# A four-layer graph network: norm roots for two graphs at once, and the last layer's mask, slope and results on other engines

## The diff under test

- `Norm.root` takes two graphs in one run: one sum and one power on two columns, then one shift instruction for each graph. It runs in every second slot. The norm has six buffers, and results come one slot later.
- In the last layer the mask (in bf16) is added on TensorE, by a matmul with the identity into the bank that then takes the turned column. The slope is one ScalarE instruction (`Prelu`) that reads that bank and adds the other column as bias. VectorE makes the row maximum from it, and also the scaled `wh`, which ScalarE made before. The normed rows of the odd graphs come from GpSimd.
- The gate of layer 0 multiplies and adds in one GpSimd instruction for each graph in place of two for a pair.

```diff
+        for i in range(2):
+            g = 2 * m + i
+            last = nc.gpsimd.tensor_scalar(gate[:, i, :], gate[:, i, :], self.row_lambda[:, g:g + 1], self.row_uniform[:, g:g + 1], ALU.mult, ALU.add)
+        last.then_inc(self.gate_done, 1)
...
-    DEPTH = 4
+    DEPTH = 6
...
+    def root(self, pool, last, count, shifted=True):
+
+        nc, first = self.nc, (last - count + 1) % self.DEPTH
+        columns = slice(first, first + count)
+        pool.wait_ge(self.var_done, last + 1)
+        nc.gpsimd.tensor_scalar(self.veps[:, columns], self.mv[:, columns, 1], 1.0, LN_EPS, ALU.mult, ALU.add)
         pool.drain()
-        root = nc.gpsimd.tensor_tensor(self.rstd[i][:], self.veps[i][:], self.sh.minus_half[:], ALU.pow)
+        root = nc.gpsimd.tensor_tensor(self.rstd[:, columns], self.veps[:, columns], self.sh.minus_half[:, 0:count], ALU.pow)
         if not shifted:
             root.then_inc(self.rstd_done, 1)
             return
         pool.drain()
-        nc.gpsimd.tensor_tensor(self.shift[i][:], self.mv[i][:, 0:1], self.rstd[i][:], ALU.mult)
-        pool.drain()
-        nc.gpsimd.tensor_tensor(self.shift[i][:], self.shift[i][:], self.sh.minus_one[:], ALU.mult).then_inc(self.rstd_done, 1)
+        for i in range(first, first + count):
+            nc.gpsimd.tensor_scalar(self.shift[:, i:i + 1], self.mv[:, i, 0:1], self.rstd[:, i:i + 1], -1.0, ALU.mult,
+                                    ALU.mult).then_inc(self.rstd_done, 1)
...
-        if there(g - 2):
-            self.norm.root(pool, self.FIRST + g - 2)
+        if there(g - 2) and g % 2 == 1:
+            self.norm.root(pool, self.FIRST + g - 2, 2)
...
-        if there(g - 4):
-            self.norm.result(act, n - 4)
+        if there(g - 5):
+            self.norm.result(act, n - 5)
...
-            self.norm.root(pool, n - 4)
+        if there(g - 4) and g % 2 == 1:
+            self.norm.root(pool, n - 4, 2)
...
-        if there(g - 5):
-            self.norm.result(act, n - 5)
+        if there(g - 6):
+            self.norm.result(act, n - 6)
...
+                sp.wait_ge(self.norm.ln_done, self.FIRST + first // 2 + 1)
+                if count == 2:
+                    sp.wait_ge(self.odd_done, first // 2 + 1)
...
         nc, n, norm = self.nc, self.FIRST + g, self.norm
         if there(g - 4):
-            norm.root(pool, n - 4, shifted=g - 4 < G - 1)
+            old = g - 4
+            if old >= G - 2:
+                norm.root(pool, n - 4, 1, shifted=old < G - 1)
+            elif old % 2 == 1:
+                norm.root(pool, n - 4, 2)
+        if there(g - 5) and g - 5 < G - 1 and g % 2 == 0:
+            i, old = (n - 5) % Norm.DEPTH, g - 5
+            pool.drain()
+            nc.gpsimd.tensor_scalar(self.sh.x[:, old, :], norm.y[i][:], norm.rstd[:, i:i + 1], norm.shift[:, i:i + 1], ALU.mult,
+                                    ALU.add).then_inc(self.odd_done, 1)
         if there(g - 2):
             old = g - 2
             pool.wait_ge(self.eh_done, old + 1)
-            norm.free(pool, n - 2)
+            if old < Norm.DEPTH:
+                norm.free(pool, n - 2)
+            elif old % 2 == 0:
+                pool.wait_ge(norm.ln_done, self.FIRST + (old - Norm.DEPTH) // 2 + 1)
+            else:
+                pool.wait_ge(self.odd_done, (old - Norm.DEPTH) // 2 + 1)
             if old == 0:
                 pool.wait_ge(norm.y_done, n - 2)
@@ -1327,16 +1345,16 @@
     def scalar(self, act, g):
         nc, n, p = self.nc, self.FIRST + g, g % 2
-        if there(g - 5) and g - 5 < G - 1:
-            self.norm.result(act, n - 5)
+        if there(g - 6) and p == 0:
+            self.norm.result(act, n - 6)
         if there(g) and p == 0:
             self.feed.copy_hi(act, n // 2 + 1)
-        if there(g - 1):
-            old = g - 1
-            act.wait_ge(self.weight_done, old + 1)
-
-            wait(act, self.h_done, old - 1)
-            nc.scalar.mul(self.wh[old % 2], self.ps_w[old % 4][:, 0:D], self.weight[old % 2][:]).then_inc(self.wh_sb, 1)
+        if there(g):
+            act.wait_ge(self.s_turned, g + 1)
+
+            wait(act, self.e_done, g - 1)
+            nc.scalar.activation(self.leaky[p][:], self.ps_s[:, 0:N], ACT.Prelu, bias=self.s_col[p][:, 1:2],
+                                 alpha=self.SLOPE).then_inc(self.leaky_done, 1)
         if there(g - 2):
             act.wait_ge(self.pos_done, g - 1)
@@ -1354,32 +1372,21 @@
     def vector(self, dve, chain, g):
         nc, n, p, norm, old = self.nc, self.FIRST + g, g % 2, self.norm, g - 1
         if there(g):
-            if g == 0:
-                dve.wait_ge(self.sh.penalty_done, PENALTY_RUNS)
-            dve.wait_ge(self.s_turned, g + 1)
-            nc.vector.scalar_tensor_tensor(out=self.logit[:], in0=self.ps_s[:, 0:N], scalar=self.s_col[p][:, 1:2], in1=self.penalty[:, g, :],
-                                           op0=ALU.add, op1=ALU.add).then_inc(self.logit_done, 1)
+            dve.wait_ge(self.leaky_done, g + 1)
+            nc.vector.tensor_reduce(self.negmax[p][:], self.leaky[p][:], op=ALU.max, axis=AX.X, negate=True).then_inc(self.max_done, 1)
         if there(old):
             dve.wait_ge(self.e_done, old + 1)
-            inverse = chain.mark(nc.vector.reciprocal(self.r_sum[:], self.e_sum[old % 2][:]))
-        if there(g):
-            dve.wait_ge(self.logit_done, g + 1)
-            slope = chain.mark(nc.vector.scalar_tensor_tensor(out=self.leaky[p][:], in0=self.logit[:], scalar=self.SLOPE, in1=self.logit[:],
-                                                              op0=ALU.mult, op1=ALU.max))
-        if there(old):
-            chain.settle(inverse)
-
-            wait(dve, self.wh_sb, old - 1)
-            nc.vector.tensor_tensor(self.weight[old % 2][:], self.r_sum[:], self.w.scale[:, 0:1], ALU.mult).then_inc(self.weight_done, 1)
+            chain.link(nc.vector.reciprocal(self.r_sum[:], self.e_sum[old % 2][:]))
+
+            wait(dve, self.h_done, old - 1)
+            nc.vector.tensor_scalar(self.wh[old % 2], self.ps_w[old % 4][:, 0:D], self.r_sum[:], self.w.scale[:, 0:1], ALU.mult,
+                                    ALU.mult).then_inc(self.wh_sb, 1)
         if there(g - 2):
             dve.wait_ge(self.h_done, g - 1)
             wait(dve, norm.y_done, n - 2 - 1)
             nc.vector.scalar_tensor_tensor(out=self.pos[p], in0=self.ps_h[p][:, 0:D], scalar=0.0, in1=self.sh.x[:, g - 2, :],
                                            op0=ALU.max, op1=ALU.add).then_inc(self.pos_done, 1)
-        if there(g):
-            chain.settle(slope)
-            nc.vector.tensor_reduce(self.negmax[p][:], self.leaky[p][:], op=ALU.max, axis=AX.X, negate=True).then_inc(self.max_done, 1)
         if there(g - 3):
             statistics = norm.statistics(dve, chain, n - 3)
         if there(g + 1):
@@ -1413,9 +1420,12 @@
             if g + 1 == 0:
                 pe.wait_ge(before.e_done, G)
-            wait(pe, self.logit_done, g + 1)
+                pe.wait_ge(self.sh.penalty_done, PENALTY_RUNS)
+            wait(pe, self.leaky_done, g + 1)
+            nc.tensor.matmul(self.ps_s[:, 0:N], self.ident[:], self.penalty[:, g + 1, :], start=True, stop=False)
             pe.wait_ge(self.s_done, g + 2)
-            nc.tensor.transpose(self.ps_s[:, 0:N], self.s_col[1 - p][:, 0:1].to_broadcast([N, N]), self.sh.ident[:]).then_inc(self.s_turned, 1)
+            nc.tensor.matmul(self.ps_s[:, 0:N], self.s_col[1 - p][:, 0:1].to_broadcast([N, N]), self.sh.ident[:],
+                             start=False, stop=True).then_inc(self.s_turned, 1)
     def project(self, pe, g):
         halves = self.feed.graph(pe, self.FIRST + g)
```

More of the change, by code:

```diff
@@ L160, in __init__ @@
         self.ident = mem.sb("ident", [128, 128])
-        self.minus_half, self.minus_one, self.eps = (mem.sb(x, [128, 1]) for x in ("minus_half", "minus_one", "eps"))
+        self.minus_half = mem.sb("minus_half", [128, 2])
         self.banks = [mem.ctx.enter_context(nc.psum_tensor(f"bank{i}", [128, BANK], F32)) for i in range(8)]
@@ L295, in constants @@
         nc.gpsimd.memset(sh.ident[:], 0.0).then_inc(sh.consts_made, 1)
-        nc.gpsimd.memset(sh.minus_one[:], -1.0).then_inc(sh.consts_made, 1)
-        nc.gpsimd.memset(sh.eps[:], LN_EPS).then_inc(sh.consts_made, 1)
         nc.gpsimd.memset(sh.minus_half[:], -0.5).then_inc(sh.consts_made, 1)
-        pool.wait_ge(sh.consts_made, 4)
+        pool.wait_ge(sh.consts_made, 2)
         nc.gpsimd.affine_select(out=sh.ident[:], in_=sh.ident[:], compare_op=ALU.not_equal, fill=1.0, base=0,
@@ L324, in make_gate @@
         gate = self.gate[p][:]
-        table = lambda t: t[:, 2 * m:2 * m + 2].unsqueeze(2).to_broadcast([N, 2, N])
         nc.gpsimd.tensor_tensor(gate, self.exp_adj[:], self.sh.adj[:, 2 * m:2 * m + 2, :], ALU.add)
@@ L329, in make_gate @@
         pool.drain()
-        nc.gpsimd.tensor_tensor(gate, gate, table(self.row_lambda), ALU.mult)
-        pool.drain()
```

(41 more changed lines are left out.)

## The program it belongs to

```python
x = _layernorm(x + _L0_gnn_ref(...))      # attention with 8 heads
x = _layernorm(x + _L1_gnn_ref(...))      # mean over neighbours, relu
x = _layernorm(x + _L2_gnn_ref(...))      # K = 3 diffusion steps
x = _layernorm(x + _L3_gnn_ref(x, adj, L3_gnn_W, L3_gnn_a), axis=-1)

def _layernorm(x, axis=-1, eps=1e-05):
    m = jnp.mean(x, axis=axis, keepdims=True)
    v = jnp.var(x, axis=axis, keepdims=True)
    return (x - m) / jnp.sqrt(v + eps)

def _L3_gnn_ref(hidden_state, adjacent_matrix, W, a):   # ALPHA 0.2, NEG_INF -9e15
    Wh = jnp.einsum('bsi,io->bso', hidden_state, W)
    Wh1 = Wh @ a[:OUT_F, :]
    Wh2 = Wh @ a[OUT_F:, :]
    e = Wh1 + jnp.swapaxes(Wh2, 1, 2)
    e = jax.nn.leaky_relu(e, negative_slope=ALPHA)
    attention = jnp.where(adjacent_matrix > 0.5, e, NEG_INF)
    attention = jax.nn.softmax(attention, axis=1)
    h_prime = jnp.einsum('bst,bto->bso', attention, Wh)
    return jax.nn.elu(h_prime)
```

## Where the time went without the edit

| | |
|---|---|
| median of three runs | 314.14 us (313.93 to 336.89) |
| profiled execution | 313.03 us, span of its slowest core 311.2 us |
| busy share of the span | PE 87%, DVE 81%, ACT 71%, POOL 45% |
| 185 to 205 us (layer 2), of 20 us | PE 20.00, DVE 18.49, ACT 14.41, POOL 13.29 |
| 280 to 290 us (layer 3), of 10 us | PE 7.67, DVE 9.24, ACT 9.50, POOL 7.94 |
| L870, upper f16 half of a pair of graphs, ACT | 583 ns each, 24 of them |
| L1364, reciprocal in layer 3, DVE | 154 ns each |
| L825, normed rows of one graph, ACT | 595 ns each, 47 of them |
| L813, norm root of one graph, POOL | 550 ns each, 48 of them |

### Profiler output for the unedited kernel

One profiled execution on the slowest core, in us unless ns is written; L12 is line 12 of the kernel. 1 busy time (PEld: TensorE's weight loads), 2 busy tenths in 40 slices (PEclk: granted clock), 3 DMA queues, 4 the chain that ended last, 5 costly groups with the idle time before them and its releaser, 6 DMA issues.

```text
span 311.2 us, 6560 instructions; the slowest of 8 cores (308.2 to 311.2 us)
## 1 busy us (share of the span) xinstructions
PE 271.8 (87%) x1972; PEld 197.8 (64%) x1972; DVE 250.9 (81%) x821; ACT 219.6 (71%) x645; POOL 140.9 (45%) x309
## 2 busy tenths in 40 slices
PE   7575999999999899999968999998999995687750
PEld 7354778777887677877746766665777673555420
DVE  2678879889898998889888599985888887899972
ACT  2156887778678586865867357788898985589983
POOL 1006050320506224050353646657677774378775
PEclk9779999999999999999999999999999999889985
DMA  7999980000000000000000000000000000001111
GB/s 175 221 313 266 277 243 13 0 2 2 2 0 3 0 3 3 0 2 0 3 0 1 2 0 0 3 1 0 3 0 3 1 0 2 1 35 36 68 67 70
DMA packets 5827, 14.19 MB, mean 46 GB/s; under 512 B 800, under 2 KB 1952, under 8 KB 5408
## 3 DMA queue, kind: packets, MB, share of 16 engines
q1 hardware_dynamic: 5792, 13.77, 15.6%
HBM read 11.67 MB, written 2.10 MB: 44 GB/s over the span
## 4 chain that ended last, share of the span: by engine, by line
PE 36%; DVE 29%; POOLq 12%; issue 9%; ACT 8%; POOL 3%; DMA 2%; SPq 0%; DVEq 0%
PE bank L86 19%; DVE a_prob L519 8%; ACT a_prob L392 6%; POOLq L817 5%; POOLq L812 5%; PE bank L719 3%; DVE a_negmax L507 3%; PE bank L1228 2%; PE bank L1234 2%; PE bank L692 2%; DVE a_weight L515 2%; POOLq L819 2%; DMA a_w_raw<-in_w_qkv 2%; PE bank L681 2%; PE bank L705 2%
## 5 line engine op out<-in xcount | busy, mean ns | idle before, releaser
L392 ACT ACTIVATE a_prob<-bank,a_negmax 128x128 f32<-128x128 f32 x128 | 45.1, 378 | 21.4 <-DVE a_negmax L507 21.4
L326 POOL TENSOR_TENSOR a_gate<-a_exp_adj,s_adj 128x256 f32<-128x256 f32 x8 | 6.3, 790 | 83.9 <-ACT a_exp_adj L386 61.2
L86 PE MATMUL bank<-a_xt_hi,a_w_hi 128*128 128x256 f16 x128 | 36.3, 284 | 3.9 <-DVE a_w_lo L564 3.9
L519 DVE SCALAR_TENSOR_TENSOR a_prob<-a_prob,a_weight,a_gate 128x128 f32<-128x128 f32 x128 | 37.9, 358 | 1.1
L86 PE MATMUL bank<-a_xt_lo,a_w_hi 128*128 128x256 f16 x128 | 36.1, 282 | 0.0
L86 PE MATMUL bank<-a_xt_hi,a_w_lo 128*128 128x256 f16 x128 | 36.1, 282 | 0.0
L719 PE MATMUL bank<-a_w_out,a_ctx_t 128*128 128x256 f32 x128 | 30.8, 383 | 0.0
L813 POOL TENSOR_TENSOR n_rstd<-n_veps,s_minus_half 128x1 f32<-128x1 f32 x48 | 26.4, 550 | 7.1 <-issue 0.4
L825 ACT ACTIVATE s_x<-n_y,n_shift,n_rstd 128x256 f32<-128x256 f32 x47 | 27.8, 595 | 2.5 <-POOL n_shift L820 2.5
L392 ACT ACTIVATION_READ_ACCUMULATOR a_prob<-bank,a_negmax 128x1 f32 x128 | 27.8, 217 | 0.0
L338 POOL TENSOR_TENSOR a_rstd<-a_veps,s_minus_half 128x1 f32<-128x1 f32 x16 | 9.8, 614 | 37.9 <-DVE a_veps L534 37.9
(11 more groups left out here) (192 smaller groups left out, 842.8 us busy)
## 6 DMA issues: line engine op xcount, KB each, us to landing
a_xt<-in_xt SPq DMA_DIRECT2D x8, 256.0 KB, 13.9
s_x<-in_x SPq DMA_DIRECT2D x2, 1024.0 KB, 15.9
result<-s_x SPq DMA_DIRECT2D x7, 256.0 KB, 2.0
a_w_raw<-in_w_qkv SPq DMA_DIRECT2D x3, 512.0 KB, 6.2
s_adj_t<-in_adj_t SPq DMA_DIRECT2D x1, 1024.0 KB, 21.0
s_adj<-in_adj SPq DMA_DIRECT2D x1, 896.0 KB, 16.2
a_w_out<-in_w_out SPq DMA_DIRECT2D x1, 512.0 KB, 13.8
b_w_in<-in_w SPq DMA_DIRECT2D x1, 512.0 KB, 20.3
```

The lines of the kernel that those rows point to most:

```text
L86: last = nc.tensor.matmul(dst, left[a][kt], right[b][kt], start=i == 0, stop=i == len(passes) - 1)
L392: last = nc.scalar.activation(self.prob[s][:, c, :], self.ps_score[s][:, c * N:(c + 1) * N], ACT.Exp, bias=self.negmax[s][:, c:c + 1], acc ...
L519: last = nc.vector.scalar_tensor_tensor(out=self.prob[s][:, c, :], in0=self.prob[s][:, c, :], scalar=self.weight[s][:, c:c + 1], in1=self. ...
```

## A guess before measuring

The last layer decides, bound by a loop of ScalarE waiting on VectorE: 314.1 + 8 (eleven graphs) - 1.5 (overlap of layers 2 and 3) and about 1 us for a slower clock gave 321.5 us, between 315.5 and 327.

## Measured

New time over old: 1.051, so slower.

| | before | after |
|---|---|---|
| median of the four runs | 314.21 us | 330.05 us |
| profiled execution | 313.03 us | 330.88 us |
| span of its slowest core | 311.2 us | 329.1 us |

The ratio of after to before is 1.051, with a 95% interval of 1.047 to 1.055: the change makes the kernel slower by 5%. (Each kernel has some executions that are several per cent longer on one die; they are left out of every ratio here.)

A forecast was written before the change was run, and what follows sets the result against it.

The forecast's parts named there:

- layers 0 to 2 would gain little and lose nothing: Layers 1 and 2: TensorE-bound, busy for the whole of 185 to 205 us, so cheaper roots and gates are worth little.
- the wait of ScalarE in each slot of the last layer: Last layer: ScalarE idles about 1.2 us from slope to lower half, giving 6.4 us a pair, 3.2 us a graph.
- the overlap of layers 2 and 3: Where layers 2 and 3 overlap: VectorE is the limit, some 0.4 us less a graph, 1 to 2 us gained in all.
- the eleven slots from graph 4 to graph 15: Last layer: eleven graphs at 0.7 us more each, 8 us lost.
- the end: Tail of the kernel: no backlog on GpSimd but a result ahead of the last root, so it comes out even.
- the clock: TensorE: being less busy, it gets a slower clock, costing about 1 us.
- The rival that did not come: Last layer: ScalarE's wait overlaps other work, 2.2 us a graph, layer overlap also shortened, 309 us; faster by over 2%: 0.09.

## Afterwards

### Why the prediction was right in its direction and wrong in its size

**The main cause.** The change cut the work of three engines in the last layer, but put two of ScalarE's instructions into a circle with VectorE and TensorE. ScalarE's lower half of graph g - 2 (the part of its result below zero, from which the exponent of the `elu` is made) waits for VectorE's positive part. That stands behind the row maximum of graph g, which waits for ScalarE's slope of graph g. In each second slot (the stretch from one graph's slope to the next) the slope stands behind the upper f16 half of the feed. The kernel went from 314.2 to 330.05 us (ratio 1.051). With the same instructions in another order on the two engines (positive part ahead of the row maximum, slope ahead of the normed rows and the upper half) it took 1.000 of before, with an interval of 0.996 to 1.004.

**Right: layers 0 to 2 would gain little and lose nothing.** On the slowest core the last layer's first graph starts at 259.90 us, before it was 260.38; on the mean of the eight cores it is 257.9 against 258.8. With the last layer's logits, slope and wh put back and all else of the change kept, the kernel took 1.005 of before (1.000 to 1.010).

**Right: the wait of ScalarE in each slot of the last layer.** It was put at 1.2 us from the durations of the row maximum, the reciprocal, wh and the positive part. It is 1.33 us in every slot, 14.7 us over eleven. The scaled wh was sized at 0.33 us by the pitch of the positive part, and is 0.46 us by pitch and 0.54 us long. A pair of slots was put at 6.4 us and takes 2.82 + 3.76 = 6.6 us at full clock.

That the engines run in program order is what makes such a loop. The Trainium skill says so in "PSUM — Partial Sum Buffer", section "Engine vs sequencer instructions": the queues of ScalarE, VectorE and GpSimd are strictly first in, first out. The trace agrees: ScalarE sat idle for 1.33 us with the attention exponent of graph g behind it in its queue, and that exponent's row maximum had been there for about 1 us.

**Wrong, and the step that failed: the overlap of layers 2 and 3.** The prediction held that VectorE is the limit there and so would gain 1 to 2 us from having less to do. From the start of graph 0 in the last layer to that of graph 4 it took 17.55 us in place of 11.90 on the slowest core. VectorE was not the limit any more: it waited, once for 3.60 us, for the slope. The slope had moved to ScalarE, where the upper half of the feed was ahead of it; that waited 4.53 us for the transposes, which TensorE runs behind a matmul of layer 2. The turned column had been ready for 2.2 us when the slope began. The step followed the load of one engine (from 260 to 270 us VectorE was busy for 9.0 us before, and for 5.5 after), and did not follow what stands ahead of the moved instruction on its new engine. A gain of 1.5 us was in the sum and a loss of 5.65 us came: 7.15 of the 10.4 us between the forecast loss of 7.5 us and the 17.9 us between the spans.

The order shows here too. With the slope alone moved ahead of the normed rows and the upper half, graph 4 started at 271.4 us on the mean of the cores, against 274.5 after the change and 270.6 before; with the positive part alone moved it was still 274.0. Even with both moved the predicted gain did not come. Graph 4 then started at 269.2 us, 1.4 us earlier than before, but layer 2's first exponent already started 1.35 us earlier (205.3 against 206.6 us).

**Too small: the eleven slots from graph 4 to graph 15.** They were to cost 8 us more, and cost 10.75 us on the slowest core. Of this, 9.2 us are there at full clock (36.2 us against 27.0 us on cores at 1.00). One of these is in the first two slots, which each hold one more instruction of normed rows left over from layer 2 (3.32 and 4.25 us in place of 2.82 and 3.76). Another 1.1 us is the lower granted clock, 0.91 in this stretch on the slowest core: one slot with the upper half in it grew from 3.76 to 4.62 us, as the upper half then waited 0.7 us for the transposes of the feed. The rest is in the kernel before, whose slowest core took 26.55 us and not 27.0.

**Wrong in size: the end.** From the last graph's slope to the end it took 14.35 us against 12.37. Even was predicted. With the last layer's logits, slope and wh put back this piece still took 13.7 us, so 1.3 us come with the new norm and the results on GpSimd. In that trace GpSimd makes the normed rows of graph 13 (0.55 us) between the last two roots, and VectorE waits 2.50 us for the last root where it waited 1.70 before: 0.8 of the 1.3 us. No run moved these normed rows, and the other 0.5 us is open.

**Too small: the clock, which was no cause of its own.** The prediction gave it 1 us. In the kernel after, the slowest core had a mean granted clock of 0.66 from 260 to 280 us, between the two levels of 1.2 and 2.4 GHz, with waits of TensorE for wh and for layer 2 in it. On that core it costs 1.1 us in the eleven slots. In the overlap the core took 17.55 us at a clock of 0.61, and cores at 0.78 or 0.79 took 15.9 to 16.6. With six extra matmuls in each slot of the last layer the clock was 1.00 on four cores, which took 15.2 us there with the extra work, still 3.9 us more than the 11.3 us of before at full clock. So the clock is worth some 3 us on the slowest core, an estimate from these stretches. But a core at 1.00 still had a span of 323.7 us, and the kernel with the extra matmuls took 1.057 of before. With both orders mended the mean clock was 0.96 to 0.97 without any extra work, as before.

**The rival that did not come.** The way to a faster kernel was that ScalarE's wait overlaps other work, at 2.2 us a slot. It did not overlap. Even with the orders mended a slot takes 2.46 us; what remains is a loop of slope, row maximum, wh, matmul and turned column.

**A term that was rightly left out: table loads.** The slope (`Prelu`) alternates with exponents on ScalarE. The Trainium skill, "ScalarE activation tables: per-element evaluation and per-set limits", section "What a function is on this engine", puts one table load of 1283 ns between functions of different sets and none within a set. In this trace the slope takes 0.35 to 0.38 us and follows the attention exponent by 0.38 us where nothing else is between, so no load stands there. The whole trace holds one table load, of 1283 ns, at its start, as before the change.

### What to carry to other kernels

When an instruction is moved to another engine, write down what stands ahead of it in that engine's program and what it stands ahead of, and follow the circle from slot to slot; the sum of busy times is only a lower bound. A consumer of old data (here the positive part of graph g - 2) belongs ahead of an instruction that waits for new data (the row maximum of graph g). Where less busy engines come with a longer time, test the order alone before the instructions: here moving two steps of them gave back all of the 5%.

### What the runs showed of the hardware

- Of two VectorE instructions that read 128x256 f32 from a bank and write it to SBUF, the multiplication by two per-partition scalars took 0.54 us (0.46 by pitch) and the one with an SBUF tensor as second operand 0.41 us (0.33 by pitch).
- On GpSimd a power on two columns took 0.70 us against 0.55 us on one, so a pair of roots saves 0.4 us. The normed rows of 128x256 took it 0.55 us, where ScalarE took 0.59 us, and a sum of two tensors of this size took it 0.74 us.
